# A ring of gather slots in a deformable-convolution kernel, cut from 12 slots to 8

## The chip, the cores and the metric

One core of one Trainium2 chip. The metric is the device time of the whole program in microseconds (us), median of the runs shown. A profiled execution gives the trace: each instruction with its engine, start and length. PE is TensorE, DVE VectorE, ACT ScalarE, POOL GpSimd, SP SyncE; PEld is the weight load of TensorE.

## The reference

Two convolution blocks on x of 4 x 1024 x 64 x 64, all in float32. The first holds the part at issue:

```
out = relu(bn1(conv1x1(x, w1)))              # 1024 -> 256 channels
offset = conv3x3(out, w_off) + b_off         # 18 numbers a pixel
for each of 9 taps: sample `out` bilinearly at the shifted, fractional position
    val = g(y0,x0)*w00 + g(y0,x1)*w01 + g(y1,x0)*w10 + g(y1,x1)*w11   # four corners
out = relu(bn2(sum over taps of w2[tap] @ val[tap]))                  # 256 -> 256
x = relu(bn3(conv1x1(out, w3)) + x)          # 256 -> 1024
```

The second block is a masked, grouped 1x1, 3x3, 1x1 bottleneck (four groups) with the same residual form.

## The kernel before

The 4 images are cut in 32 row blocks of 8 rows (512 pixels, 4 tiles of 128). A software pipeline runs over 42 steps; in step `s` stage A (first 1x1 convolution) works on block `s`, T (offsets) on block `s-1`, B (sampling and the deformable product) on block `s-8`, C (third convolution and residual) on block `s-9`, E (end of the second layer) on block `s-10`. Two steps make one turn of a loop (`Fori`), with some steps unrolled. In the text a block is named by its number in stage B, 0 to 31, so that block 11 is at work in step 19. While A runs (blocks 0 to 23 of B) SP loads each x block, 2 MB, for A, and again for C, 2 MB; from block 24 on A has ended and only C's load is left.

Stage A writes its 256-channel pixels into a table in DRAM (`corner_tables`), so laid out that one entry of 4 KB holds all four corners of a position. For each tap `k` and tile `t` GpSimd issues one indirect DMA (L378) that gathers 128 entries, 512 KB, into a slot of `corners`, a ring of `GS` slots of 4 KB a partition. The order is tap by tap, four tiles a tap, 36 gathers a block. The slot is `(4*(9*par+k)+t) % GS`, and before it is filled again GpSimd waits until the third and last DVE pass on its old content is done:

```
if low > LAG_B or TILES * k + t >= GS:
    last = TILES * k + t - GS
    pool.wait_ge(fma, N_FMA * h + 12 * (last // TILES) + 9 + last % TILES)
    pool.sem_inc(pool_waits, 1)
nc.gpsimd.indirect_dma_start(corners[:, slot, :], None, table, ...).then_inc(gathered[slot], 16)
```

What uses a gathered tile, in the order of the engines' hand-written programs:

- ACT, function `corner0(k+2)` in its turn `k` (L698): scales corner 0 of tap `k+2` into `val`, a buffer two taps deep. It waits for that gather. In the same in-order program stand the copies of the transposed values out of PSUM (`valT_copy`, L712) and the relus of the other stages (`y_relu`, `mid_relu`, `out_relu`, `deformed_relu`).
- DVE, function `interpolate` (L952): in its turn `k` three passes, corners 1, 2 and 3, each over the four tiles of tap `k+1`, with the work of other stages between them; ahead of them `valT_low(k-1)` (L962), the low part of the split transposed values. The pass for corner 3 frees the slot.
- PE: `turn_val(k)` (L482) transposes tap `k` after that pass, then `tap(k-1)` (L501 to L503) multiplies, 12 matmuls. Between them stand the convolutions of the other stages.

At the start GpSimd zeroes `corners`, `mid`, `ga` and `offs` (L356) and then signals `zeroed`, which PE waits for ahead of its first matmul; SP uses the zeroed `corners` as the source that clears the tables' borders.

Of the kernel before, what the change touches and what calls it, by code (L numbers as in the profile page):

```python
# [26 lines left out]
COLS = SPAN + 1  # L27
CELL = 2 * CMID
ENTRY = 2 * CELL
GS = 12  # L30
EPS = 1e-5

LAG_T, LAG_B, LAG_C, LAG_E = 1, BPI, BPI + 1, BPI + 2
# [15 lines left out]
def build_program(nc, x, maskb, w1, w2, w3, woff, boff, bn, gw1, gw2, gw3, consts, out):  # L49
    NB = x.shape[0]  # L50
    with ExitStack() as ctx:
        def sb(name, shape, dt=F32):
            return ctx.enter_context(nc.sbuf_tensor(name, shape, dt))

        def sem(name):
            return ctx.enter_context(nc.semaphore(name))
# [43 lines left out]
        samples_in = sb("samples_in", [P, 2, 5 * TILES * TAPS])  # L100
        corners = sb("corners", [P, GS, ENTRY])
        val = sb("val", [P, 2, TILES, CMID])
# [69 lines left out]
        samples_loaded = [sem(f"samples_loaded{i}") for i in range(2)]  # L172
        gathered = [sem(f"gathered{i}") for i in range(GS)]
        first_corner = sem("first_corner")
# [179 lines left out]
        def _(pool):  # L354
# [6 lines left out]
            def step(s, par, on, low):  # L361
# [8 lines left out]
                for k in range(TAPS):  # L370
                    for t in range(TILES):
                        slot = (4 * (TAPS * par + k) + t) % GS
# [4 lines that stand above are left out]
# [255 lines left out]
        def _(act):  # L632
            def step(s, par, on, low):
# [47 lines left out]
                def corner0(k):  # L681
# [12 lines left out]
                    for tile in range(TILES):  # L694
                        n = TILES * (TAPS * bpar + k) + tile
                        act.wait_ge(gathered[n % GS], 16 * (n // GS + 1) + 16 * (2 * TILES * TAPS // GS) * (block // 2))
                        w = TAPS * tile + k
# [392 lines left out]
```

## Time and profile before

| | |
|---|---|
| median of 3 runs | 2955.66 us (2954.71 to 2958.09) |
| the profiled execution | 2955.66 us |
| its span in the trace | 2953.8 us |
| PE / DVE / ACT / POOL busy | 95% / 78% / 43% / 42% of the span |
| DMA | 863.50 MB, mean 292 GB/s, of it 604.05 MB in the gathers' queue q0 |

A busy share is an average over stages. The profile lists, for each group of instructions, its busy time and the idle time of its engine just ahead, with what ended that idle time.

### The profile page before, as it was taken

How to read it: one execution, taken by the hardware profiler on the slowest of the kernel's cores; microseconds unless marked ns; L12 is line 12 of the kernel's file. 1: busy time of each engine (PE TensorE's matmuls, PEld its weight loads, DVE VectorE, ACT ScalarE, POOL GpSimd, SP SyncE). 2: the span in 40 equal slices, each digit the busy share in tenths (PEclk: the TensorE clock that was granted, in tenths of full speed). 3: DMA queues.
4: the chain of work that ended last, by engine and by line, in shares of the span. 5: the costliest groups of instructions: out<-in, count | busy, mean ns of one | idle time of the engine just before them, and what ended most of it. 6: DMA issues, size and time to landing. Idle time of an engine off the chain costs nothing.

```text
span 2953.8 us, 45116 instructions
## 1 busy us (share of the span) xinstructions
PE 2809.9 (95%) x12064; PEld 1553.2 (53%) x12064; DVE 2306.2 (78%) x5439; ACT 1265.0 (43%) x2530; POOL 1246.2 (42%) x1160
## 2 busy tenths in 40 slices
PE   7969999999999999999999999999999999999998
PEld 3435555555555555455455555555555555555552
DVE  2138888887878878788787878878888898888871
ACT  1224444444444444444444444444444444444442
POOL 2025544434434434344443434444444455555530
PEclk9989999999999999999999999999999999999999
DMA  7679988888888888888888888888888888888862
GB/s 272 201 251 338 318 285 323 319 318 284 302 294 280 322 299 300 288 277 311 297 326 275 301 294 290 313 300 302 310 293 285 288 329 314 319 311 318 325 240 79
DMA packets 263070, 863.50 MB, mean 292 GB/s; under 512 B 31746, under 2 KB 72834, under 8 KB 254336
## 3 DMA queue, kind: packets, MB, share of 16 engines
q0 software_dynamic: 165888, 604.05, 58.1%
q1 hardware_dynamic: 78592, 190.68, 18.9%
q10 hardware_dynamic: 18432, 67.12, 5.6%
q8 instruction: 44, 0.72, 0.1%
q14 instruction: 114, 0.93, 0.1%
HBM read 747.72 MB, written 114.02 MB: 292 GB/s over the span
## 4 chain that ended last, share of the span: by engine, by line
PE 82%; DVE 9%; issue 5%; ACT 1%; DMA 1%; another core or an unknown queue 1%; POOL 1%; DVEq 0%; SPq 0%; ACTq 0%; POOLq 0%
PE psA L413 11%; PE psR L521 11%; PE psD L501 9%; PE psD L503 9%; PE psD L502 9%; PE psR L553 8%; PE psV L482 8%; PE psA L449 4%; DVE val L952 4%; PE psR L534 4%; PE psR L570 4%; PE psR L576 2%; DVE y L935 2%; PE psD L449 1%
## 5 line engine op out<-in xcount | busy, mean ns | idle before, releaser
L378 POOL DMA_INDIRECT corners<-corner_tables,samples_in x1152 | 1230.8, 1068 | 1607.8 <-DVE val L952 1154.1
L952 DVE SCALAR_TENSOR_TENSOR val<-corners,samples_in,val 128x256 f32<-128x256 f32 x3456 | 1417.3, 478 | 77.8 <-ACT val L698 64.3
L712 ACT ACTIVATE valT_hi<-psV 128x512 fp32r<-128x512 f32 x576 | 311.7, 592 | 898.0 <-PE psD L503 694.5
L962 DVE TENSOR_TENSOR valT_lo<-psV,valT_hi 128x512 fp32r<-128x512 f32 x576 | 370.5, 685 | 264.2 <-ACT valT_hi L712 227.3
L521 PE MATMUL psR<-deformed,w_sb 128*128 128x512 f32 x1024 | 485.5, 616 | 46.8 <-DVE y L883 44.7
L698 ACT ACTIVATE val<-corners,samples_in 128x256 f32<-128x256 f32 x1152 | 490.5, 503 | 33.1 <-DMA corners<-corner_tables,samples_in 25.6
L501 PE MATMUL psD<-valT_hi,w_hi 128*128 128x512 f32 x1152 | 484.4, 421 | 0.4 <-DVE valT_lo L962 0.4
L502 PE MATMUL psD<-valT_hi,w_lo 128*128 128x512 f32 x1152 | 456.3, 396 | 0.0
L503 PE MATMUL psD<-valT_lo,w_hi 128*128 128x512 f32 x1152 | 455.9, 396 | 0.0
L482 PEld LDWEIGHTS psV<-const_sb,val 128*128 128x128 f32 x2304 | 264.5, 142 | 192.7 <-issue 131.1
L413 PE MATMUL psA<-x_sb,w_sb 128*128 128x512 f32 x768 | 356.5, 603 | 5.1 <-DMA x_sb<-in_x 5.1
L521 PEld LDWEIGHTS psR<-deformed,w_sb 128*128 128x128 f32 x1024 | 194.9, 197 | 273.2 <-issue 201.1
L482 PE MATMUL psV<-const_sb,val 128*128 128x128 f32 x2304 | 308.2, 276 | 30.5 <-DVE valT_lo L962 20.6
L731 ACT ACTIVATE y<-y,bn_shift 128x512 f32<-128x512 f32 x256 | 179.9, 721 | 365.6 <-DVE y L883 290.8
L553 PE MATMUL psR<-ga,gw_sb 64*64 64x512 f32 x2304 | 261.5, 594 | 2.7 <-DVE ga L912 1.9
L501 PEld LDWEIGHTS psD<-valT_hi,w_hi 128*128 128x128 f32 x1152 | 217.6, 189 | 60.0 <-issue 17.8
L503 PEld LDWEIGHTS psD<-valT_lo,w_hi 128*128 128x128 f32 x1152 | 217.1, 188 | 53.3
L502 PEld LDWEIGHTS psD<-valT_hi,w_lo 128*128 128x128 f32 x1152 | 218.2, 189 | 41.6 <-issue 1.9
L413 PEld LDWEIGHTS psA<-x_sb,w_sb 128*128 128x128 f32 x768 | 141.1, 190 | 187.2 <-issue 177.3
L883 DVE SCALAR_TENSOR_TENSOR y<-psR,bn_scale,y 128x512 f32<-128x512 f32 x256 | 189.5, 743 | 30.5 <-PE psR L521 30.4
L553 PEld LDWEIGHTS psR<-ga,gw_sb 64*64 64x64 f32 x2304 | 83.0, 132 | 150.2 <-issue 150.2
L570 PE MATMUL psR<-gb,gw_sb 64*128 64x512 f32 x512 | 144.5, 641 | 15.4 <-DVE y L935 8.1
(78 smaller groups left out, 1571.5 us busy)
## 6 DMA issues: line engine op xcount, KB each, us to landing
y<-in_x SPq DMA_DIRECT2D x128, 512.0 KB
out<-y ACTq DMA_DIRECT2D x128, 512.0 KB
x_sb<-in_x SPq DMA_DIRECT2D x48, 1024.0 KB
corner_tables<-x_sb SPq DMA_DIRECT2D x128, 256.0 KB
corners<-corner_tables,samples_in POOLq DMA_INDIRECT x1152
y<-in_x SPq DMA_DIRECT2D x8, 2048.0 KB, 10.2
corner_tables<-corners SPq DMA_DIRECT2D x8, 1139.0 KB, 5.7
samples_dram<-samples SPq DMA_DIRECT2D x32, 90.0 KB
```

The costliest lines, as they stand in the source:

```text
L378: nc.gpsimd.indirect_dma_start(corners[:, slot, :], None, table, bass.IndirectOffsetOnAxis(ap=index[:, TAPS * t + k:TAPS * t + k + 1], axi ...
L413: mm = pe.matmul(psA[m][:], w1_sb[:, half * KC // 2 + k, m * P:(m + 1) * P], y[:, bpar, half * KC // 2 + k, :] if blow < LAG_B else x_sb[: ...
L482: mm = pe.transpose(psV[m][:, tile * P:(tile + 1) * P], val[:, (par + k) % 2, tile, m * P:(m + 1) * P], ident)
L501: pe.matmul(psD[o][:], w2_hi[:, m, k, chunk], valT_hi[:, m, :], start=first, stop=False)
L502: pe.matmul(psD[o][:], w2_lo[:, m, k, chunk], valT_hi[:, m, :], start=False, stop=False)
L503: mm = pe.matmul(psD[o][:], w2_hi[:, m, k, chunk], valT_lo[:, m, :], start=False, stop=last)
L521: mm = pe.matmul(psR[m % 2][:], w3_sb[:, k, m * P:(m + 1) * P], deformed[:, k, :], start=k == 0, stop=k == MC - 1)
L553: mm = pe.matmul(psR[half][64 * slot:64 * slot + 64, :], gw2_sb[rows, slot, j, :], ga[rows, par, slot, ky:ky + ROWS, kx:kx + IMG], start=j ...
L698: nc.scalar.activation(val[:, (bpar + k) % 2, tile, :], corners[:, n % GS, 0:CMID], ACT.Copy, scale=samples_in[:, bpar, w:w + 1]).then_inc ...
L712: nc.scalar.activation(valT_hi[:, m, :], psV[m][:], ACT.Copy).then_inc(valT_ready, 1)
L952: nc.vector.scalar_tensor_tensor(acc, corners[:, n % GS, corner * CMID:(corner + 1) * CMID], samples_in[:, bpar, w:w + 1], acc, ALU.mult, ...
L962: nc.vector.tensor_tensor(valT_lo[:, m, :], psV[m][:], valT_hi[:, m, :].bitcast(F32), ALU.subtract).then_inc(valT_rest, 1)
```

## The change

The ring gets 8 slots in place of 12. All that follows from `GS` follows: the size of `corners` (48 KB to 32 KB a partition), the number of semaphores `gathered` (12 to 8), the slot numbers, and the pass that each gather waits for. A gather of tap `k` waited for the last pass of tap `k-3` and now waits for that of tap `k-2`; the first 8 gathers of the first block are issued without a wait, instead of 12.

```
-GS = 12
+GS = 8
```

The number, the size and the order of the gathers, and all that PE, DVE and ACT do, stay as they are.

## Rows read from the trace of the kernel before

**Rows 1.** The page's part 1, busy time of the engines.
```profile
PE 2809.9 (95%) x12064; PEld 1553.2 (53%) x12064; DVE 2306.2 (78%) x5439; ACT 1265.0 (43%) x2530; POOL 1246.2 (42%) x1160
```

**Rows 2.** Groups of instructions: count | busy, mean ns | idle before.
```profile
L378 POOL DMA_INDIRECT corners<-corner_tables,samples_in x1152 | 1230.8, 1068 | 1607.8 <-DVE val L952 1154.1
L952 DVE SCALAR_TENSOR_TENSOR val<-corners,samples_in,val 128x256 f32<-128x256 f32 x3456 | 1417.3, 478 | 77.8 <-ACT val L698 64.3
```

**Rows 3.** The waits: us in total, times, longest.
```profile
POOL corners L378 <- DVE val L952: 1154.1, 273, 12.0
...
ACT val L698 <- DMA corners<-corner_tables,samples_in: 25.6, 13, 11.1
```

**Rows 4.** Timeline of the start: start, length, engine, line.
```profile
0.76 10.34 POOL L356 MEMSET corners<- 128x12288 f32 x1 [0.29 <-POOLq L1082]
...
2.62 0.43 SPq L241 DMA_DIRECT2D y<-in_x  x1
...
16.15 17.88 PE L413 MATMUL psA<-y,w_sb 128*128 128x512 f32 x36 [16.15 <-POOLq L358]
```

**Rows 5.** DMA issues by line: count, KB each, median us to landing.
```profile
y<-in_x SPq DMA_DIRECT2D x8, 2048.0 KB, 10.2
```

**Rows 6.** Timeline of a stretch without other loads, block 9's end.
```profile
1034.13 1.66 DVE L952 SCALAR_TENSOR_TENSOR val<-corners,samples_in,val 128x256 f32<-128x256 f32 x4
...
1039.40 0.94 POOL L378 DMA_INDIRECT corners<-corner_tables,samples_in  x1 [0.30 <-issue]
```

**Rows 7.** The gathers' queue from 1036.5 to 1045.1 us: packets, MB, share.
```profile
q0 software_dynamic: 576, 2.10, 75.2%
```

**Rows 8.** Timeline of block 11's start, beside the loads of x.
```profile
1141.52 1.66 DVE L952 SCALAR_TENSOR_TENSOR val<-corners,samples_in,val 128x256 f32<-128x256 f32 x4
...
1151.30 1.70 ACT L698 ACTIVATE val<-corners,samples_in 128x256 f32<-128x256 f32 x4
...
1155.37 3.24 DVE L952 SCALAR_TENSOR_TENSOR val<-corners,samples_in,val 128x256 f32<-128x256 f32 x8
...
1159.19 1.66 DVE L952 SCALAR_TENSOR_TENSOR val<-corners,samples_in,val 128x256 f32<-128x256 f32 x4
...
1165.66 1.04 PE L482 MATMUL psV<-const_sb,val 128*128 128x128 f32 x8
```

**Rows 9.** Queue q0 from 1142.7 to 1158.3 and to 1159.2 us.
```profile
q0 software_dynamic: 555, 2.06, 37.0%
...
q0 software_dynamic: 659, 2.43, 40.6%
```

**Rows 10.** Timeline of block 0, taps 6 and 7.
```profile
240.36 1.20 POOL L378 DMA_INDIRECT corners<-corner_tables,samples_in  x1 [6.02 <-DVE val L952]
...
247.80 4.84 DVE L952 SCALAR_TENSOR_TENSOR val<-corners,samples_in,val 128x256 f32<-128x256 f32 x12
...
253.39 1.16 PE L482 MATMUL psV<-const_sb,val 128*128 128x128 f32 x8 [1.68 <-DVE valT_lo L962]
...
254.55 0.51 ACT L698 ACTIVATE val<-corners,samples_in 128x256 f32<-128x256 f32 x1 [0.54 <-DMA corners<-corner_tables,samples_in]
```

**Rows 11.** Timeline of blocks 28 and 29, with stage A ended.
```profile
2592.63 1.04 PE L482 MATMUL psV<-const_sb,val 128*128 128x128 f32 x8
...
2656.57 1.66 DVE L952 SCALAR_TENSOR_TENSOR val<-corners,samples_in,val 128x256 f32<-128x256 f32 x4
...
2666.70 1.04 PE L482 MATMUL psV<-const_sb,val 128*128 128x128 f32 x8
...
2669.53 1.70 ACT L698 ACTIVATE val<-corners,samples_in 128x256 f32<-128x256 f32 x4
2670.07 3.26 DVE L952 SCALAR_TENSOR_TENSOR val<-corners,samples_in,val 128x256 f32<-128x256 f32 x8 [0.40 <-ACT val L698]
...
2673.91 1.67 DVE L952 SCALAR_TENSOR_TENSOR val<-corners,samples_in,val 128x256 f32<-128x256 f32 x4
...
2678.12 1.04 PE L482 MATMUL psV<-const_sb,val 128*128 128x128 f32 x8
```

**Rows 12.** Queue q0 from 2626.7 to 2671.8 us.
```profile
q0 software_dynamic: 2926, 10.68, 70.4%
```

## The prediction, made before the changed kernel ran

> **What bounds the kernel now.** I read the busy shares first [rows 1]: PE is busy for 95% of the span, DVE for 78%, so PE sets the time and any price of the change must arrive as idle PE. Then the groups and the waits for the two users of the ring. GpSimd stands idle for 1154.1 us in 273 waits because the slot that it wants is still in use by the DVE passes of L952 [rows 2, 3]. So the ring is full nearly all the time: each group of four gathers (one tap; "burst" below) is issued the moment that a last pass frees four slots. On the other side ACT waited for a gather only 13 times, 25.6 us in all [rows 3]. With 12 slots the gathers are therefore limited by the ring, yet early enough. The question is how early.
>
> **What moves.** The last pass of tap j sent off the burst of tap j+3; now it sends off that of tap j+2. DVE's passes themselves come as before, so bursts go out at the same moments, of the same size, beside the same other transfers. Only what they carry is one tap more urgent. That makes the trace of before usable: the flight time of a burst sent at a given moment can be read from it, and held against the moment at which the nearer tap is wanted. No instruction is added or removed but four semaphores and part of one memset.
>
> **Flight time, undisturbed.** The last pass that starts at 1034.13 us ends at 1035.79; the fourth gather is issued at 1039.40 [rows 6], as GpSimd needs 1.07 us for each [rows 2] and some 0.3 between. A gather leaves 144 packets in q0 (165,888 by the 1152 gathers would be the whole kernel's; four make 576), and 576 have come by 1045.1 [rows 7]. From the end of the pass to the last landing: 9.3 us.
>
> The Trainium skill (DMA: Bandwidth & Descriptors, "Anatomy of one DMA — SWDGE (gpsimd) path") fits a DMA from GpSimd as 2.0 us plus bytes at 436 GB/s, an estimate of 3.2 us for one of 512 KB, so 3.6 + 3.2 = 6.8 us for the burst from the pass's end. The trace has 1045.1 - 1039.4 = 5.7 us for the last gather, so it does not agree, and by the page's figure no tap of the later stages would be late; that case is the first rival below.
>
> **Flight time beside the loads of x.** At the start of block 11 the pass of tap 0 ends at 1143.18 [rows 8]. Its burst has 555 packets landed at 1158.3, and by 1159.2 more than its 576 [rows 9]: some 15.5 us. In the changed kernel this burst is tap 2. ACT copies tap 2 from 1151.30, the fourth tile from about 1152.5 [rows 8], 9.3 us after the pass, so this copy comes 6 us late and ends near 1159.3. DVE starts the first pass of that tile at 1155.37 + 3 x 0.41 = 1156.6 and is held up by 2.7 to 3.1 us. Its last pass ends at 1160.85 + 3.0 = 1163.9, and PE wants the tap at 1165.66 [rows 8]: hidden, with 1.8 us to spare. The other taps of this stage, read the same way, come out alike or better (DVE runs several us ahead of PE here), as do the steps in which DVE itself comes late to tap 1. **Stage with A, blocks 2 to 23: 0 us**; the price if the 1.8 us are gone is what a burst is later than now.
>
> **The start.** GpSimd zeroes 12288 columns in 10.34 us, and PE's first matmul waits for GpSimd until 16.15 [rows 4]. A third less is 4096/12288 x 10.34 = 3.4 us. The first x block is issued at 2.62 and takes about 10.2 [rows 5], 12.8, so PE can start at 12.8: **-3.3 us**. Bounds: 0, if the later loads of the first steps then bind instead, and -3.4.
>
> **Block 0.** Here PE has little other work and follows directly on DVE. The burst that GpSimd sends from 240.36 is tap 7 now, and ACT waits for its last tile until 254.55 [rows 10]. In the changed kernel it is tap 6. DVE's first pass on the fourth tile of tap 6 is at 247.80 + 1.2 = 249.0 and would become 254.55 + 0.5 = 255.05, 6.0 us late. Its passes end at 252.64, and PE's transposes start at 253.39 [rows 10], so 0.7 is cover: PE is 5.3 us late. Taps 7 and 8 are then sent late too. If they fly the undisturbed 9.3 us the delay stays near 5; if they keep their present, crowded flight it nears 10. I take **+6.5 us**, bounds 4.5 and 10.
>
> **After stage A, blocks 24 to 31.** Here PE has less work beside stage B: from 2592.63 to 2666.70 is one block [rows 11], 74.1/9 = 8.2 us a tap, and the cover is thin. The changed ring makes a loop of two taps: last pass, burst, copy on ACT, three DVE passes, last pass. Two taps of PE are 16.5 us. The pass of tap 0 of block 29 ends at 2658.24 and sends the fifth burst since 2626.7 (after those of taps 5 to 8 of block 28). Five are 5 x 576 = 2880 packets, and 2926 have passed at 2671.8, with the first of the sixth among them [rows 11, 12]: landed at about 2671.6, a flight of 13.4. The copy is 0.5, and from the fourth tile's first pass (2670.07 + 1.2) to the end of its last (2675.58) are 4.3 us [rows 11]. Sum 18.2: 1.7 more than PE gives. With the undisturbed 9.3 it is 14.1: 2.4 less. Taken alone the burst of 2658 is 1 us late, and PE's transposes at 2678.12 leave 2.5 after the pass [rows 11]: hidden. But bursts beside the 2 MB load of C follow each other, each adds 1.7 to the same loop, and DVE, ACT's `valT_copy`, `y_relu` and `deformed_relu` behind the late copy share that cover. I take one such excess a block that reaches PE: 8 x 1.7 = 13.6, **+14 us**. Bounds: 0 (the cover takes all) and two excesses a block, 27.
>
> **Sum.** -3.3 + 0 + 6.5 + 14 = +17.2. The profiled execution took 2955.66 (span 2953.8 and 1.9 around it), which is also the median: 2955.66 + 17.2 = 2972.9, so **2973 us**, slower by 0.6%.
>
> **Rivals.**
> - *The shallower ring is hidden everywhere but at the start.* For it: the same reading leaves 22 blocks untouched, and late bursts may find emptier queues. Against it: in block 0 the burst would have to land by about 248.5, 8.1 us after its first issue, where ACT saw 14.2 [rows 10]. It decides if bursts land about 9.3 us after the pass also after stage A and in block 0. Then only the memset is left: 2955.66 - 3.3 = 2952.4, not slower. Chance 0.22. By the Trainium skill's fit, above, this is the case that would come.
> - *The stage with A loses too.* If bursts fly 2 us longer than now beyond the cover of 1.8 us in each of the 22 blocks, which needs some 3.8 us more flight at the block's start, PE loses 44 us: 2973 + 44 = 3017. For it: DMA beside the x loads is already crowded [rows 9]. Against it: total traffic and its moments do not change, so nothing makes flights longer but PE's own delays. Chance 0.11.
> - *Faster by more than the memset.* Only if the loads of x gained from gathers that ask less. Chance 0.04; it would be about 2948.
>
> **Chances and range.** The forecast has 0.63. What a measurement here can tell from no change is about 0.2%, 6 us. Forecast and second rival are slower by more, 0.74; the first rival lies within, 0.22; faster 0.04. The low end is the first rival, 2952. The high end takes the upper bounds, -3.3 + 10 + 27 = +34, and 12 for the stage with A (half a us in most of its blocks): 3002. The likeliest case's own range is 2957 to 2990.
>
> **What would show it.** The first matmul starts near 12.8 rather than 16.15. GpSimd's total wait for L952 hardly changes, as the moments of issue stay. ACT's waits at L698 for DMA, 25.6 us now, rise several times over (6 us in each of 22 block starts are 132 us, of which DVE's and PE's own delays take a part; I expect 80 to 250), at block starts and from 2270 us on; DVE's idle time ahead of L952 for ACT (64.3 us now) rises too. PE's idle grows by about 7 us between 240 and 300 us and by about 2 us a block after stage A, while the blocks between keep their length. I am wrong if those blocks lengthen, if ACT waits and PE nevertheless does not, or if bursts shorten once they are late: my flight times are those of a ring that ran one tap ahead.

## The result, and the profile of the changed kernel

| | before | changed |
|---|---|---|
| median | 2955.18 us | 3053.78 us (3049.41 to 3058.21, 4 runs) |
| ratio | | 1.0331, interval 1.0310 to 1.0351 |
| span in the trace | 2953.8 us | 3053.0 us |

The kernel is slower by 3.3%, 98.6 us. The forecast was 2973 us in a range of 2952 to 3002, so it missed: the sign was right, the size was not.

First the page of the changed kernel: busy time (part 1), the chain of work that ended last (part 4), the groups of the ring's users and of PE's transposes (part 5), and the gathers' line of the DMA issues (part 6).

```profile
PE 2839.3 (93%) x12064; PEld 1564.4 (51%) x12064; DVE 2311.4 (76%) x5439; ACT 1290.1 (42%) x2530; POOL 1233.8 (40%) x1160
...
PE 63%; DMA 13%; DVE 10%; issue 7%; POOL 3%; ACT 2%; DVEq 0%; SPq 0%; ACTq 0%; POOLq 0%
...
L378 POOL DMA_INDIRECT corners<-corner_tables,samples_in x1152 | 1221.7, 1061 | 1722.7 <-DVE val L952 1268.8
L952 DVE SCALAR_TENSOR_TENSOR val<-corners,samples_in,val 128x256 f32<-128x256 f32 x3456 | 1426.8, 477 | 220.0 <-ACT val L698 179.8
L698 ACT ACTIVATE val<-corners,samples_in 128x256 f32<-128x256 f32 x1152 | 517.5, 505 | 371.1 <-DMA corners<-corner_tables,samples_in 365.9
...
L482 PE MATMUL psV<-const_sb,val 128*128 128x128 f32 x2304 | 313.5, 279 | 72.9 <-DVE valT_lo L962 65.9
...
corners<-corner_tables,samples_in POOLq DMA_INDIRECT x1152, 6.0
```

The instruction counts are those of [rows 1]. PE is 29 us busier and stands idle 70 us longer (213.7 of the span against 143.9). Gathers are now 13% of the chain; in the kernel before DMA of every kind was 1% of it. The waits say the same (us in total, times, longest): GpSimd's wait rose only from 1154.1 us [rows 3], but ACT waited for a gather 258 times instead of 13.

```profile
POOL corners L378 <- DVE val L952: 1268.8, 272, 12.1
...
ACT val L698 <- DMA corners<-corner_tables,samples_in: 365.9, 258, 10.9
...
DVE val L952 <- ACT val L698: 179.8, 132, 6.9
```

Where the 99 us of span arose is read by cutting both traces at the same piece of work: the start of PE's transposes (L482) of tap 0 of blocks 0, 3, 8 and 23, and those of the last tap of all. Each row is one stretch: its bounds and length, the busy time of PE, PEld, DVE, ACT and POOL, PE's granted clock as a share of the full one, DMA's share and GB/s. First before:

```profile
207.21:446.12 238.91, 219.75 (x900) 134.14 (x901) 200.22 (x486) 106.68 (x216) 125.25 (x113) 0.95 0.89 320
446.12:880.09 433.97, 425.77 (x1862) 236.47 (x1861) 363.50 (x856) 197.04 (x395) 188.21 (x180) 0.99 0.86 305
880.09:2208.43 1328.34, 1283.98 (x5581) 713.04 (x5580) 1098.73 (x2585) 592.06 (x1185) 566.67 (x540) 0.98 0.85 299
2208.43:2870.07 661.64, 639.57 (x2973) 365.51 (x2972) 581.54 (x1318) 310.94 (x641) 339.46 (x308) 1.00 0.86 307
```

And the changed kernel:

```profile
204.19:447.62 243.43, 219.64 (x900) 134.18 (x901) 201.15 (x486) 108.82 (x216) 120.39 (x112) 0.95 0.85 302
447.62:901.21 453.59, 432.65 (x1862) 239.76 (x1860) 364.45 (x856) 199.95 (x395) 184.15 (x180) 0.98 0.83 293
901.21:2265.59 1364.38, 1295.24 (x5582) 717.75 (x5581) 1100.74 (x2585) 601.22 (x1185) 561.78 (x540) 0.98 0.83 291
2265.59:2969.22 703.63, 650.20 (x2973) 368.18 (x2972) 586.05 (x1318) 321.73 (x641) 347.32 (x312) 0.99 0.83 292
```

So: start -3.0 (207.21 to 204.19), blocks 0 to 2 +4.5, blocks 3 to 7 +19.6, blocks 8 to 22 +36.0, blocks 23 to 31 +42.0. Block 23 is the last of the stage with A, so that its own row, before and changed, belongs to that stage:

```profile
2208.43:2292.30 83.87, 79.39 (x358) 44.73 (x357) 73.22 (x174) 39.36 (x79) 37.49 (x36) 0.98 0.85 301
...
2265.59:2357.70 92.11, 82.33 (x358) 46.87 (x357) 74.91 (x177) 40.14 (x79) 36.81 (x36) 0.94 0.80 281
```

It is 8.2 us longer. The forecast's terms were thus: start -3.3, measured -3.0; block 0 +6.5, measured +4.5 (blocks 0 to 2); stage with A 0, measured 55.6 + 8.2 = 63.8; blocks 24 to 31 +14, measured 42.0 - 8.2 = 33.8. Nearly two thirds of the loss are where it said that nothing would be lost.

**The start.** These two rows answer to [rows 4]:

```profile
0.76 6.92 POOL L356 MEMSET corners<- 128x8192 f32 x1 [0.29 <-POOLq L1082]
...
12.78 7.50 PE L413 MATMUL psA<-y,w_sb 128*128 128x512 f32 x11 [12.78 <-POOLq L358]
```

**One block beside the loads of x.** Block 11 before: PE's transposes of tap 0, then, from where [rows 8] end, the add and the relu of the third convolution's tile 3, then the copies of tap 1 out of PSUM.

```profile
1149.69 1.04 PE L482 MATMUL psV<-const_sb,val 128*128 128x128 f32 x8
...
1160.77 0.74 DVE L883 SCALAR_TENSOR_TENSOR y<-psR,bn_scale,y 128x512 f32<-128x512 f32 x1
1161.55 0.72 ACT L731 ACTIVATE y<-y,bn_shift 128x512 f32<-128x512 f32 x1 [1.52 <-DVE y L883]
...
1162.18 1.06 ACT L712 ACTIVATE valT_hi<-psV 128x512 fp32r<-128x512 f32 x2
1162.79 1.29 DVE L962 TENSOR_TENSOR valT_lo<-psV,valT_hi 128x512 fp32r<-128x512 f32 x2 [1.27 <-ACT valT_hi L712]
```

The same block of the changed kernel, where tap 0 is transposed at 1174.19 rather than 1149.69 (24.5 later):

```profile
1166.03 1.66 DVE L952 SCALAR_TENSOR_TENSOR val<-corners,samples_in,val 128x256 f32<-128x256 f32 x4
...
1174.19 1.04 PE L482 MATMUL psV<-const_sb,val 128*128 128x128 f32 x8
...
1186.08 0.51 ACT L698 ACTIVATE val<-corners,samples_in 128x256 f32<-128x256 f32 x1 [0.93 <-DMA corners<-corner_tables,samples_in]
...
1189.27 1.66 DVE L952 SCALAR_TENSOR_TENSOR val<-corners,samples_in,val 128x256 f32<-128x256 f32 x4
...
1190.85 0.74 DVE L883 SCALAR_TENSOR_TENSOR y<-psR,bn_scale,y 128x512 f32<-128x512 f32 x1
1191.62 0.72 ACT L731 ACTIVATE y<-y,bn_shift 128x512 f32<-128x512 f32 x1 [1.52 <-DVE y L883]
...
1192.25 1.06 ACT L712 ACTIVATE valT_hi<-psV 128x512 fp32r<-128x512 f32 x2
1192.86 1.29 DVE L962 TENSOR_TENSOR valT_lo<-psV,valT_hi 128x512 fp32r<-128x512 f32 x2 [1.27 <-ACT valT_hi L712]
...
1193.61 1.25 PE L482 MATMUL psV<-const_sb,val 128*128 128x128 f32 x8 [3.29 <-DVE valT_lo L962]
```

The last pass of tap 0 ends at 1167.69 and sends the burst of tap 2. Its fourth tile reaches ACT at 1186.08, 18.4 us later; the prediction had 15.5. The last passes of tap 2 end at 1190.93. Before they ended 11.2 us after the transposes of tap 0 began (1160.85 - 1149.69), now 16.7: they are 5.6 late. PE loses 3.45 (1193.61 - 1165.66 - 24.5), so the cover was 2.1, not 4.8. PE does not wait for the passes but for `valT_lo` of tap 1: DVE's `y_add(3)` stands behind the last passes, ACT's `y_relu(3)` waits for it and has `valT_copy(1)` queued behind it, DVE's `valT_low(1)` waits for that, and PE's `turn_val(2)` for this. From the end of the passes this chain takes 2.7 us (1190.93 to 1193.61); before, 4.8 passed, of which the chain filled all but 2.1.

Why 15.5 was too short is seen when the same packet count is made here. The queue q0 from 1167.2 to 1183.5 us and to 1184.0:

```profile
q0 software_dynamic: 564, 2.08, 36.4%
...
q0 software_dynamic: 612, 2.27, 38.0%
```

The 576th packet falls near 1183.6, 15.9 us after the pass, about as before. But the fourth tile is there only at 1186.08: the count of packets ends 2.4 us ahead of the last landing. The Trainium skill (DMA: Bandwidth & Descriptors, "Why a DMA increments its semaphore by 16 and not by 1") says that the engines that carry one DMA finish independently and that only the full 16 mean that all data has landed. The trace agrees: of the 16 additions to the semaphore of the fourth slot 15 come from 1182.87 to 1184.98 us, and the last at 1186.05. The packets of the next burst, issued from 1178.36 on, are in the same queue, and so the count can be complete while one engine still owes some of this burst; that this is what filled it is likely and not shown packet by packet.

The same additions were recorded in the trace of the kernel before. There the last one for the fourth gather of this burst stands at 1160.76 us, 17.6 after the pass (1143.18), and not 15.5. Over blocks 3 to 22 the flight of this burst, from the end of the pass of tap 0 to the last addition for its fourth gather, is 17.2 us in the median before and 18.3 changed. (Additions of some engines are missing in the trace before, so 17.2 may be a little low.) The flight was long already, and it grew by about 1 us.

**After stage A.** Block 28 of the changed kernel: PE's transposes of tap 6, the last tile of tap 7 and what stands behind it:

```profile
2720.60 1.09 PE L482 MATMUL psV<-const_sb,val 128*128 128x128 f32 x8
...
2722.66 0.51 ACT L698 ACTIVATE val<-corners,samples_in 128x256 f32<-128x256 f32 x1 [2.06 <-DMA corners<-corner_tables,samples_in]
2723.20 2.07 DVE L952 SCALAR_TENSOR_TENSOR val<-corners,samples_in,val 128x256 f32<-128x256 f32 x5 [2.08 <-ACT val L698]
2725.19 1.28 DVE L927 SCALAR_TENSOR_TENSOR gb<-psR,maskx 128x512 f32<-128x512 f32 x2
...
2726.52 1.13 PE L570 MATMUL psR<-gb,gw_sb 64*128 64x512 f32 x4 [2.03 <-DVE gb L927]
...
2727.58 3.31 PE L576 MATMUL psR<-y,const_sb 128*128 128x512 f32 x4
```

The same work in the kernel before, from its timeline:

```profile
2636.16 1.09 PE L482 MATMUL psV<-const_sb,val 128*128 128x128 f32 x8
...
2637.75 1.28 DVE L927 SCALAR_TENSOR_TENSOR gb<-psR,maskx 128x512 f32<-128x512 f32 x2
...
2639.98 1.13 PE L570 MATMUL psR<-gb,gw_sb 64*128 64x512 f32 x4
...
2641.04 1.98 PE L576 MATMUL psR<-y,const_sb 128*128 128x512 f32 x4
```

The late tile holds up DVE's passes, and with them `gb_mask`, which stage E on PE needs: PE stands 2.03 us there before it comes to the transposes of tap 7 at all. `gb_mask` came 1.6 us after the transposes of tap 6 (2637.75 - 2636.16) and now comes 4.6 after (2725.19 - 2720.60).

### The profile page after: what moved, and what is told of

Same layout as the page of the kernel before. It is cut to its first block, busy times and chain, and to the rows that moved or that the text cites. A ratio compares the mean times of both kernels' runs of the same rounds, so it can differ in the third digit from the quotient of the medians.

```text
span 3053.0 us, 45120 instructions
## 1 busy us (share of the span) xinstructions
PE 2839.3 (93%) x12064; PEld 1564.4 (51%) x12064; DVE 2311.4 (76%) x5439; ACT 1290.1 (42%) x2530; POOL 1233.8 (40%) x1160
## 4 chain that ended last, share of the span: by engine, by line
PE 63%; DMA 13%; DVE 10%; issue 7%; POOL 3%; ACT 2%; DVEq 0%; SPq 0%; ACTq 0%; POOLq 0%
DMA corners<-corner_tables,samples_in 13%; PE psR L521 9%; PE psA L413 8%; PE psD L501 7%; PE psD L503 7%; PE psD L502 7%; PE psR L553 6%; PE psV L482 6%; DVE val L952 6%; PE psA L449 4%; PE psR L534 4%; PE psR L570 3%; POOL corners L378 3%; PE psD L449 1%; DVE y L935 1%
## 5 line engine op out<-in xcount | busy, mean ns | idle before, releaser
L698 ACT ACTIVATE val<-corners,samples_in 128x256 f32<-128x256 f32 x1152 | 517.5, 505 | 371.1 <-DMA corners<-corner_tables,samples_in 365.9
L482 PEld LDWEIGHTS psV<-const_sb,val 128*128 128x128 f32 x2304 | 266.3, 143 | 240.9 <-issue 134.2
L482 PE MATMUL psV<-const_sb,val 128*128 128x128 f32 x2304 | 313.5, 279 | 72.9 <-DVE valT_lo L962 65.9
L501 PEld LDWEIGHTS psD<-valT_hi,w_hi 128*128 128x128 f32 x1152 | 220.9, 192 | 60.7 <-issue 17.8
L883 DVE SCALAR_TENSOR_TENSOR y<-psR,bn_scale,y 128x512 f32<-128x512 f32 x256 | 189.4, 742 | 28.5 <-PE psR L521 28.5
```

The costliest lines, as they stand in the source:

```text
L482: mm = pe.transpose(psV[m][:, tile * P:(tile + 1) * P], val[:, (par + k) % 2, tile, m * P:(m + 1) * P], ident)
L501: pe.matmul(psD[o][:], w2_hi[:, m, k, chunk], valT_hi[:, m, :], start=first, stop=False)
L698: nc.scalar.activation(val[:, (bpar + k) % 2, tile, :], corners[:, n % GS, 0:CMID], ACT.Copy, scale=samples_in[:, bpar, w:w + 1]).then_inc ...
```

## Experiments

Each ratio is to the kernel before on the same chip. The table gives, for each kernel, how much each stretch is longer than in the kernel before (in the last two rows: than in the kernel named behind "to"; their ratios are to the kernel before like the others), cut at the same starts of L482 as above. "3-22" lies in the stage with A, whose last block, 23, stands in the last column. Two things blur the stretches. Five kernels in which no gather waits as with nine or eight slots (e1_memset, e5_order12, e7_wait10, e8_cut12, e11_half12) lie between -5.5 and +0.2 in blocks 0 to 2. And the stretches of all kernels are held against one trace, while the kernel before took 2954 to 2955 us on some chips and 2963 to 2966 on those of e5 to e12: there e7_wait10, e8_cut12 and e5_order12, each within 0.1% of the kernel before on its chip, still show +6.6, +7.5 and +12.1 in blocks 23 to 31. So several us of that column in the rows from e10_few to e12_gb8 are likely the chip's, while blocks 3 to 22 differ by 2 us at most in those three.

| kernel | ratio (95%) | start | blocks 0-2 | 3-22 | 23-31 |
|---|---|---|---|---|---|
| changed kernel | 1.0331 (1.0310 to 1.0351) | -3.0 | +4.5 | +55.6 | +42.0 |
| e2_wait8 | 1.0345 (1.0329 to 1.0361) | 0.0 | +6.0 | +45.7 | +50.1 |
| e3_tap2 | 1.0216 (1.0196 to 1.0235) | +0.4 | -6.0 | +36.0 | +33.6 |
| e4_not2 | 1.0214 (1.0196 to 1.0233) | -0.5 | +8.4 | +12.2 | +39.6 |
| e10_few | 1.0251 (1.0235 to 1.0267) | -0.2 | +8.0 | +33.2 | +39.1 |
| e7_wait10 | 1.0006 (0.9997 to 1.0016) | +0.9 | +0.2 | +1.0 | +6.6 |
| e6_gs9 | 1.0049 (1.0033 to 1.0066) | -2.2 | +2.6 | +19.0 | +3.7 |
| e5_order8 | 1.0282 (1.0265 to 1.0299) | -3.6 | +6.3 | +44.7 | +48.6 |
| e12_gb8 | 1.0274 (1.0257 to 1.0291) | -3.0 | +7.1 | +56.1 | +41.5 |
| e9_cut8, to e8_cut12 | 1.0113 (1.0096 to 1.0130) | -3.0 | +12.3 | +9.7 | +22.2 |
| e11_half8, to e11_half12 | 0.9953 (0.9937 to 0.9970) | -4.7 | +8.5 | +1.1 | -1.8 |

**e1_memset: the short memset alone.** The ring keeps 12 slots; only the columns of eight are zeroed.

```
-            for t in (corners, mid, ga, offs):
-                nc.gpsimd.memset(t[:], 0.0).then_inc(zero_steps, 1)
+            for t in (corners[:, 0:8, :], mid[:], ga[:], offs[:]):
+                nc.gpsimd.memset(t, 0.0).then_inc(zero_steps, 1)
```

> 12 slots and all waits as before; at the start GpSimd zeroes only the first 8 slots' columns (8192 instead of 12288). The part of the change that I priced at -3.3 us, alone. If the start is bound by that memset down to the stages behind it, the time is 2955.2 - 3.3 = about 2952, and PE's first matmul starts at 12.8 us. If the later loads of the first steps take it back, it is 2955 as before, with the first matmul at 12.8 all the same.

2951.95 us against 2954.21, ratio 0.9993 (0.9984 to 1.0002). In the trace PE's first transposes come 4.3 us earlier. The gain is of the forecast's size and too small to be told from no change.

**e2_wait8: the wait of eight slots alone.** Memory, semaphores and memset stay those of 12 slots.

```
-                        if low > LAG_B or TILES * k + t >= GS:
+                        depth = 8
+                        if low > LAG_B or TILES * k + t >= depth:
...
-                            last = TILES * k + t - GS
+                            last = TILES * k + t - depth
```

> The ring keeps its 12 slots, semaphores and memset; only GpSimd's wait ahead of each gather is that of an 8-slot ring (last pass of tap k-2 instead of k-3). Theory: the whole loss comes from when a gather may be sent. Then the time is that of the changed kernel plus the longer memset, 3053.8 + 3.4 = 3057 (3050 to 3062). Rival: the loss comes from the smaller ring itself (where it lies, fewer semaphores, slots written closer to those being read). Then it stays near 2955.

3056.71 us, ratio 1.0345: the whole loss. It lies in when a gather may be sent, and in nothing else that the change touches. Its waits show the same picture (its lines stand one further down):

```profile
POOL corners L379 <- DVE val L953: 1263.2, 273, 12.1
...
ACT val L699 <- DMA corners<-corner_tables,samples_in: 346.6, 236, 10.9
```

**e3_tap2 and e4_not2: which tap is late.** In the first only the gathers of tap 2 wait as with eight slots, in the second all but those.

```
+                        depth = 8 if k == 2 else GS        # e3_tap2
+                        depth = GS if k == 2 else 8        # e4_not2
```

> 12 slots; only the four gathers of tap 2 of each block wait as in an 8-slot ring (for the last pass of tap 0, at the block's start, beside the loads of x). Theory: in blocks 3 to 22 that one burst makes nearly all of the loss; the changed trace has 19.3 of 19.6 us of blocks 3 to 7 and 32 of 36 us of blocks 8 to 22 at PE's transposes of taps 2 and 3, and 18 of 42 us after stage A. So I expect +50 to +80 us over before, 3005 to 3035. Rival: the loss is spread over the loop of two taps, every burst a little late, and one tap alone costs little: under +20 us. One thing may make it worse than in the changed kernel: tap 3's burst is sent right behind tap 2's.

> The reverse: every tap but tap 2 waits as in an 8-slot ring; tap 2 keeps its 12-slot wait. Theory: the blocks 3 to 22 lose next to nothing (flights of the other taps are 9.2 to 14 us, and DVE runs ahead there), but tap 3, sent at its 8-slot moment behind the crowded start, and taps 0, 7 and 8 after stage A still lose: +15 to +45 us, 2970 to 3000. Rival as above: if it is the loop of two taps, leaving one tap out hardly helps, and the time is above 3030.

3020.72 and 3015.16 us, the first inside its expected range, the second 15 us above it. In blocks 3 to 22 tap 2 alone costs 36.0 and the others 12.2 us, together about what e2_wait8 costs there (45.7): most of the sum is made by one tap in each block, whose burst flies beside the x loads. (In e3_tap2 the gathers of tap 3 follow straight behind those of tap 2, which the changed kernel does not do.) In blocks 23 to 31 the two add up to 73 where both together cost 50.1. There each alone does most of the harm, so the loss isn't tied to one burst.

**e5_order8: the chain behind tap 2 shortened.** In the steps with A, `y_add(2)` and `y_add(3)` go behind `valT_low(1)` on DVE, and ACT's `y_relu(2)` and `y_relu(3)` behind `valT_copy(1)`; the ring has eight slots.

```
-                        1: each(y_relu, 0, 1, 2, 3),
-                        2: each(mid_relu, 0, 1),
+                        1: each(y_relu, 0, 1),
+                        2: each(y_relu, 2, 3) + each(mid_relu, 0, 1),
...
-                beside[1] += c1[1] + c2[1] + each(y_add, 2) + c3[1] + each(y_add, 3)
+                    beside[1] += c1[1] + c2[1] + c3[1]
+                    beside[2] += each(y_add, 2, 3) + c1[2] + c2[2] + c3[2]
...
```

> The changed kernel (8 slots) with two hand-written orders altered, in the steps with stage A only: DVE does y_add(2) and y_add(3) behind valT_low(1) instead of among the passes of tap 2; ACT does y_relu(2) and y_relu(3) behind valT_copy(1) and the copy of tap 3 instead of ahead of them. No wait and no transfer is altered. Theory: the late copy of tap 2 reaches PE through these queues (passes of tap 2, y_add(3), y_relu(3), valT_copy(1), valT_low(1), then PE's turn_val(2)), which left 2 us of cover and not the 4.8 us between pass and transposes. Without y_add, y_relu and valT_copy in that chain it is 2.5 to 3 us shorter, so the blocks 3 to 22 should lose some 20 us instead of 56: 3015 to 3030. Rival: PE waits for the late passes themselves, whatever stands behind them. Then nothing is gained, 3045 to 3060.

3048.93 us against 2963.38, ratio 1.0282. Less than expected. A stretch of block 9:

```profile
1005.29 1.25 PE L482 MATMUL psV<-const_sb,val 128*128 128x128 f32 x8
...
1010.40 1.09 PE L432 MATMUL psA<-const_sb,mid 128*128 128x128 f32 x8 [1.05 <-ACT mid L649]
...
1016.11 0.51 ACT L698 ACTIVATE val<-corners,samples_in 128x256 f32<-128x256 f32 x1 [3.18 <-DMA corners<-corner_tables,samples_in]
...
1019.89 1.99 PE L521 MATMUL psR<-deformed,w_sb 128*128 128x512 f32 x4 [1.28 <-DVE y L883]
```

The transposes of tap 2 (1005.29) wait for nothing now: the chain that the theory names was the one that bound. But summed over blocks 3 to 22 the loss at tap 2 fell from 39.2 us to 4.5, and taps 3 and 4, with 12.4 and -0.6 before the reordering, now lose 17.5 and 22.0. The late passes of tap 2 also send the burst of tap 4 late, ACT waits 3.18 us for it at 1016.11, and PE stands for what is queued behind (L649, L883). Most of the delay was moved by two taps, and 11 of 55.6 us were removed (44.7 in blocks 3 to 22).

**e6_gs9 and e7_wait10: how steep.** `GS = 9`, and 12 slots with the wait of ten.

```
-GS = 12
+GS = 9                              # e6_gs9
...
+                        depth = 10  # e7_wait10
```

> The ring with 9 slots. The first tile of each tap may then be sent one tap sooner, the other three one pass of one tile (0.4 us) sooner; and since GpSimd sends three in a row behind the pass instead of four, the last one lands some 1.5 to 2.5 us sooner. Theory: the loss is lateness beyond a cover of a few us (3.5 us a block beside the loads of x), so this small step gives back more than half of it: 2975 to 3005. Rival: the loss goes with the number of slots, 100 us for 4 slots, 25 for each: 3030.

> 12 slots, every gather waits as in a ring of 10: the first two tiles of a tap go one tap sooner than with 8, the last two at the 8-slot moment, but behind a queue of two on GpSimd instead of four. Theory (lateness beyond a cover of a few us): at least as good as 9 slots, which lost 16 us: 0 to +12 us over before. Rival (loss in proportion to the slots taken away): half of 100, +50 us.

2979.81 us against 2963.38, and 2964.71 against 2963.70. Depths 12, 10, 9 and 8 cost 0, 0.06, 0.49 and 3.3%, of which the 0.06 is not told from nothing. With nine slots only the first gather of a burst comes a tap earlier, and the other three are issued one place sooner (1.24 us, 0.94 and 0.30 between). In the trace the flight of the burst sent by tap 0's pass (as defined above, blocks 3 to 22) has fallen from 18.3 us in the median to 15.1. That takes away four fifths of the loss, which fits a loss that is a small excess over a cover.

**e8_cut12 and e9_cut8: the loads beside the burst.** C's load of x brings 16 of 128 partitions; C then adds old values in the other 112. 12 and 8 slots.

```
-  sp.dma_start(y[:, cpar, 2 * q:2 * q + 2, :], x[c, :, 2 * q:2 * q + 2, :]).then_inc(y_in[q], 16)
+  sp.dma_start(y[0:16, cpar, 2 * q:2 * q + 2, :], x[c, 0:16, 2 * q:2 * q + 2, :]).then_inc(y_in[q], 16)
```

> The kernel before (12 slots) with the load of x for stage C left out but for 16 of 128 partitions, so the residual is added from old contents: 2 MB a block less for the DMA engines, from the same queue and with the same waits. It is the base for the next run. PE sets the time here, so I expect no more than -15 us (2940 to 2955).

> The same cut in the changed kernel (8 slots). Theory: bursts are late because they fly beside the loads of x at a block's start (17 us instead of 9.5). With C's load nearly gone the flight there falls to 10 to 12 us (A's own load is left), under or near the cover: the cost of 8 slots over 12, 99 us with the loads, falls to 10 to 35 us in the blocks beside A, and after A to near 10. So this run is 15 to 45 us above the one with 12 slots and the same cut. Rival: the undisturbed flight of 9.3 us and GpSimd's serial issue are what is too long for a two-tap ring; then the difference stays above 60 us.

2963.42 and 2998.67 us: with 12 slots the load costs nothing, with 8 its absence takes two thirds of the loss (35 us instead of 98). In blocks 3 to 22 9.7 us are left of 55.6, in blocks 23 to 31 22.2 of 42.0. So the crowding by C's loads is most of the loss in the first and about half in the second.

**e11_half12 and e11_half8: a shorter flight.** Each gather fetches the first half of every entry; corners 2 and 3 come from what the slot held before.

```
-                            corners[:, slot, :], None, table,
+                            corners[:, slot, 0:CELL], None, table,
```

> 12 slots; each gather fetches only the first half of its entries (2 KB of 4 KB), so that corners 2 and 3 are computed from old contents of the slot. Same number of gathers, same issue on GpSimd, half the bytes. The base for the next run. PE sets the time: 0 to -15 us against before.

> The same halved gathers with 8 slots. GpSimd still needs 1.25 us for each, so the last of four goes off 3.6 us behind the pass as now, but beside the loads of x the flight should fall from 17 to 11 us or less, and alone from 9.5 to about 7.5. Theory: lateness beyond the cover is the whole cost of the shallower ring. Then 8 slots cost at most 15 us over 12 slots with the same halved gathers. Rival: something else in the ring of 8 (GpSimd's waits, order of issue) costs as well; then more than 30 us remain.

2952.21 and 2952.04 us: the depth no longer matters. At the start of block 11 of e11_half8 the pass of tap 0 ends at 1140.07, and the fourth tile is copied at 1153.95, at most 13.9 us after instead of 18.4:

```profile
1138.41 1.66 DVE L952 SCALAR_TENSOR_TENSOR val<-corners,samples_in,val 128x256 f32<-128x256 f32 x4
...
1153.95 0.51 ACT L698 ACTIVATE val<-corners,samples_in 128x256 f32<-128x256 f32 x1 [1.92 <-issue]
...
1162.55 1.04 PE L482 MATMUL psV<-const_sb,val 128*128 128x128 f32 x8
```

PE goes on from tap 0 (1146.58) to tap 2 in 15.97 us, as before (1149.69 to 1165.66). Together with e2_wait8 this shows the cause: the time from a freed slot to a landed tile, against the cover. The landings recorded in the traces bear it out. With the waits of eight or nine slots, the median flight of the burst behind tap 0's pass and the loss a block, both over blocks 3 to 22, are:

| kernel | flight, us | loss a block, us |
|---|---|---|
| e11_half8, to e11_half12 | 13.0 | 0.1 |
| e6_gs9 | 15.1 | 1.0 |
| e9_cut8, to e8_cut12 | 15.3 | 0.5 |
| e2_wait8 | 17.8 | 2.3 |
| changed kernel | 18.3 | 2.8 |

(In all traces but the last some additions are missing, and their flights may be a little longer than shown.) Block 11 says the same: a loss of 3.45 us at a flight of 18.4 puts the point from which PE loses near 15. ACT still waits 134.4 us for gathers in e11_half8 (89 times), and it costs PE nothing.

**e5_order12: the reordering with 12 slots**, and the short memset.

```
(the edits of e1_memset and of e5_order8)
```

> 12 slots with the two altered orders of the run before (y_add and y_relu of chunks 2 and 3 later) and the shorter memset. No tap is late here, so the orders should change nothing (0 to -5 us) and the memset gives its 3.3 us at most: 0.997 to 1.001 of before. If it were much faster, the chain through y_relu would have been costing time before as well.

2961.48 us against 2963.70, ratio 0.9991 (0.9982 to 1.0000): not clearly faster than the kernel before.

**e10_few: the deep wait only where a tap is short.** Waits of eight, but taps 2 and 3 in steps with A and taps 0, 2 and 7 after it keep that of 12.

```
+                        depth = GS if k in ((2, 3) if "A" in on else (0, 2, 7)) else 8
```

> 12 slots, every gather waits as in a ring of 8, but for those of taps 2 and 3 in the steps with stage A, and of taps 0, 2 and 7 in the steps behind it, which keep the 12-slot wait. Theory: the loss of 100 us is made by those taps, where the DVE passes of the late tap hold up work that PE wants soon (y_add, y_relu and valT_copy; gb_mask at tap 7; valT_low) and hardly by the rest: block 0 keeps its 8, some us elsewhere, so +8 to +25 us over before. Rival: the loss is a property of the two-tap loop as a whole and moves to the next tap, as it did with the altered orders: +45 us or more.

3036.66 us, ratio 1.0251: not the small cost expected, but one of the size that the rival gave. ACT's wait for gathers is short (83.6 us), but a mixed depth sends eight gathers at a time, so the run changes the bursts too. It also shows waits with no releaser in the profile, ACT at `valT_copy` 85.3 us in 12 times, where the kernel before has 26.2 us in 4. What these are stays open, and because of them and of the changed bursts the run does not decide between the theories.

**e12_gb8: `gb_mask` ahead of the late passes.** Eight slots; after stage A DVE does `gb_mask` first in its turn 6.

```
-                    beside[6] += c1[6] + c2[6] + each(gb_mask, 0, 1) + c3[6]
+                    beside[6] += each(gb_mask, 0, 1) + c1[6] + c2[6] + c3[6]
```

> The changed kernel (8 slots); only in the steps behind stage A DVE does gb_mask (both banks) ahead of the passes of tap 7 and not between its second and its third. In the changed trace PE's gconv3 waits 2.0 us for gb_mask, which waits behind the late passes. Theory: tap 7's share of the loss, 10 us in this profile (20 in that of the run with 12 slots and the 8-slot waits), goes away, and with PE's turn_val(7) up to 3 us sooner in each of 8 blocks the time falls by 8 to 20 us, to 3034 to 3046 on the scale of 3054 (ratio to before 1.026 to 1.031). Rival: the gain is taken back at the next tap, as with the first altered orders: within 5 us of the changed kernel.

3047.98 us against 2965.82, ratio 1.0274. The ratio lies in the expected range and is 0.57% below that of the changed kernel, 17 us by the ratios; the times themselves are 5.8 us apart, on two chips. Over blocks 23 to 31, tap 7 lost 10.0 us in the changed kernel and loses 0.4 now, so its stall was `gb_mask` behind the late passes. But taps 0 and 2 rose from 13.6 and 14.2 to 16.1 and 21.6, and the profiled execution, with 3059.07 us the slowest of four, has 41.5 us in this stretch against 42.0. So part of the delay taken off one tap came back at another, as in e5_order8; how much of it was really gained stays open, as the changed kernel did not run on this chip.

## Why the prediction was wrong, point by point

- **PE is the bound, the ring is full, and the price comes as idle PE**: right. 70 of the 99 us are idle PE; of the rest some 20 us come with the lower level of the granted clock (last section).
- **Bursts go at the same moments, and the flight times of the old trace hold**: nearly right. The flight of the burst in block 11 rose from 17.6 us to 18.4 by the landings, and from 15.5 to 15.9 by packets; GpSimd's wait rose only by 115 us.
- **Start, -3.3**: right, the first matmul at 12.78, the first transposes 3.0 earlier.
- **Block 0, +6.5**: about right, +4.5 over blocks 0 to 2, a stretch that is uncertain by some us. PE's steps to its transposes of taps 6 and 7, the two that the forecast named first, are together 8.0 us longer in block 0.
- **"Stage with A, blocks 2 to 23: 0 us"**: this step failed: blocks 3 to 22 lost 55.6 us and block 23 another 8.2. Two errors, of 2.9 and 2.7 us, met a forecast margin of 1.8. The flight beside the loads was read as the moment when 576 packets had passed, 15.5; in block 11 the last tile took 18.4, of which 17.6 stood in the old trace already. The cover was read as the distance from the last pass to PE's transposes, 4.8 us, as if nothing lay between. Something lay between that must also happen: `y_add(3)`, `y_relu(3)`, `valT_copy(1)` and `valT_low(1)`, 2.7 us of work in the in-order queues of DVE and ACT. With the real cover of 2.1 and the flight as it was read the block would already have lost about 1 us (3.05 late by the prediction's own sum); with both, 3.45. e3_tap2 shows the tap, e9_cut8 and e11_half8 the flight, e5_order8 the chain.
- **After stage A, +14**: the mechanism was right, the term too small; blocks 24 to 31 measured +33.8, beyond the bound of 27 too. The flight was not the error: the last landing of the burst sent at 2658.24 is recorded at 2671.62, the 13.4 us forecast, and the median of this burst over these blocks is 14.2 before and 14.3 changed. The prediction took one excess of 1.7 us a block and let it end there. A late tap also delays other stages' work behind it on DVE (2.03 us at `gb_mask` in the rows above) and sends the tap after next late, so that more than one excess is paid in a block: 4.2 us on average over eight.
- **ACT's waits, "80 to 250" us**: 365.9, too low for the same two reasons.
- **The rivals**: "the stage with A loses too" was the one that came, with 0.11; its 44 us for that stage are below the 63.8 found. It asked for 3.8 us more flight, and about 1 us came: the flights had been nearly that long all the time, and the cover was smaller than read. The first rival, all hidden, is what e11_half8 makes true, with half the bytes in each gather. The prediction said that it would be wrong "if those blocks lengthen"; they did, by 3.0 us each (63.8 over the 21 blocks from 3 to 23).

Open: the waits without a releaser in e10_few, and how the loss after stage A (e4_not2 has 39.6 us in blocks 23 to 31 without tap 2) divides over its bursts.

## What to carry to other kernels

The depth of a ring is worth nothing until the flight exceeds the cover, and then all at once: here a depth of 10 costs 0.06%, 9 costs 0.49%, 8 costs 3.3%. Read the flight at the last user's wait or by the slowest part of the transfer, not by a packet count; and read the cover as what is left after every instruction that stands in the in-order queues between the late one and the bound engine. A loop of two taps hands a delay on to the tap after next, so reordering work behind one late tap (e5_order8, e12_gb8) mostly moves the stall: it gained 0.5 to 0.6% of the 3.3%, by ratios taken on different chips, where one more slot gained four fifths.

## What the runs showed of the hardware beyond this

A stall of PE can cost more than its length. In the stretch behind the 2.03 us wait at 2726.52 the granted clock is 0.68, and in the same stretch before, it is 1.00. A row gives the bounds, the length, the busy times with PE's first, and the clock third from the end. The changed kernel:

```profile
2726.50:2731.00 4.50, 4.48 (x10) 1.80 (x11) 4.50 (x11) 1.86 (x5) 2.72 (x3) 0.68 0.63 218
```

And the kernel before:

```profile
2639.90:2644.40 4.50, 3.64 (x13) 1.40 (x12) 1.97 (x5) 1.89 (x5) 3.26 (x4) 1.00 0.97 339
```

So part of it ran at the lower of the two levels, 1.2 GHz rather than 2.4, and the four matmuls of L576 took 3.31 us instead of 1.98. In the three later stretches above the same instructions took PE 6.9, 11.3 and 10.6 us more, 29 of the 99 us. Held against each other matmul by matmul, some 20 of these come from those that ran at the lower level in one trace and not in the other; most of the other 9 from single matmuls right behind a wait, which the trace shows 0.27 us longer at the full clock. The fall doesn't follow each stall: behind the 3.29 us of block 11 the matmuls keep their 0.39 us.

Zeroing by GpSimd went by its columns, 6.92 us for 8192 and 10.34 for 12288. A gather of 512 KB lands in the median 6.0 us after its issue in the changed kernel, and the fourth of a burst beside the x loads comes 18.4 us after the slots were freed.
